# Sums of squared keys in tiles of 64 rows by 32 columns, the two row groups in two banks

**Trace summary.** One profiled execution on the slowest core, in us unless ns is written; L12 is line 12 of the kernel. 1 busy time (PEld: TensorE's weight loads), 2 busy tenths in 40 slices (PEclk: granted clock), 3 DMA queues, 4 the chain that ended last, 5 costly groups with the idle time before them and its releaser, 6 DMA issues. The chain is left out here.

```text
span 4412.2 us, 128749 instructions
## 1 busy us (share of the span) xinstructions
PE 3758.5 (85%) x50656; PEld 2377.7 (54%) x50848; DVE 3458.9 (78%) x4380; ACT 2555.3 (58%) x3985; POOL 2227.9 (50%) x2155
## 2 busy tenths in 40 slices
PE   3777777768989999999899999989899989999896
PEld 1222222246666666666666666656566666666664
DVE  5999999957777877777787778777777778777774
ACT  2444444336666666666666666666666666666663
POOL 1444344445555555555555555555555555555552
PEclk7777777789999999999999999999999999999998
DMA  1000000044444444444444444444444444444443
GB/s 34 3 3 3 3 3 3 3 110 104 108 98 103 122 110 106 96 101 110 111 102 100 101 115 116 102 104 97 118 106 101 96 101 105 118 104 101 105 99 91
DMA packets 122713, 376.62 MB, mean 85 GB/s; under 512 B 35272, under 2 KB 41040, under 8 KB 112816
## 3 DMA queue, kind: packets, MB, share of 16 engines
q1 hardware_dynamic: 122224, 368.87, 34.2%
HBM read 50.11 MB, written 4.19 MB: 12 GB/s over the span
## 5 line engine op out<-in xcount | busy, mean ns | idle before, releaser
L1228 POOL TENSOR_TENSOR pr<-pr,qinv 128x512 f32<-128x512 f32 x384 | 422.5, 1121 | 1355.3 <-DVE pr L1335 1355.3
L889 PE MATMUL ring<-xin,wqk 128*128 128x256 f32 x3072 | 742.6, 388 | 89.0 <-issue 52.1
L889 PEld LDWEIGHTS ring<-xin,wqk 128*128 128x128 f32 x3072 | 579.4, 192 | 314.5 <-issue 152.6
L1070 ACT ACTIVATE sqs<-ring 128x512 f32<-128x512 f32 x768 | 441.9, 594 | 277.8 <-PE ring L889 275.7
L303 PE MATMUL ps_y<-hc,m_ident 128*128 128x512 f32 x512 | 389.7, 904 | 231.2 <-DVE hc L534 231.2
L1116 ACT COPY prt<-ps_p 64x1024 f32<-64x1024 f32 x384 | 386.7, 1007 | 320.9 <-PE ps_p L949 318.7
L1297 DVE SCALAR_TENSOR_TENSOR sines<-ring,parq,tabs 128x512 f32<-128x512 f32 x768 | 569.4, 741 | 0.0
L1342 DVE TENSOR_REDUCE ssum<-pr 128x16 f32<-128x1024 f32 x192 | 234.0, 1219 | 389.6 <-ACT pr L1099 388.1
L1218 POOL TENSOR_TENSOR qr<-qr,moved 128x512 f32<-128x512 f32 x384 | 497.7, 1317 | 4.6 <-DMA moved<-sines 4.6
L1218 POOL TENSOR_TENSOR kr<-kr,moved 128x512 f32<-128x512 f32 x384 | 483.1, 1279 | 3.1 <-DMA moved<-sines 3.1
L447 POOL TENSOR_TENSOR dBu<-dtx,bsp 128x1024 f32<-128x1024 f32 x128 | 326.6, 2552 | 288.5 <-ACT bsp L388 164.8
(11 more groups left out here) (130 smaller groups left out, 6374.1 us busy)
## 6 DMA issues: line engine op xcount, KB each, us to landing
moved<-sines SPq DMA_DIRECT2D x1536, 128.0 KB, 2.3
vals<-vals SPq DMA_DIRECT2D x96, 768.0 KB
tabs<-in_tables SPq DMA_DIRECT2D x49, 512.0 KB, 3.5
vals<-vals SPq DMA_DIRECT2D x96, 128.0 KB
vals<-vhalo SPq DMA_DIRECT2D x96, 128.0 KB
vhalo<-vals SPq DMA_DIRECT2D x95, 128.0 KB, 2.9
wqk<-in_wqk SPq DMA_DIRECT2D x12, 512.0 KB, 4.5
wv<-in_wv SPq DMA_DIRECT2D x6, 512.0 KB, 5.4
```

Of the source, the lines that this page charges most:

```text
L889: last = nc.tensor.matmul(ps_of(job)[:, TILE * c:TILE * (c + 1)], wqk[:, kq, 4 * o + 2 * g + c, :], xin[:, b, :], start=True, stop=True)
L1070: nc.scalar.activation(sqs[:, kq, 2 * g:2 * g + 2, :], ps_of(job), ACT.Square).then_inc(squared, 1)
L1228: nc.gpsimd.tensor_tensor(v, v, factor.unsqueeze(2).broadcast_to([P, NWIN, 2 * WIN]), ALU.mult).then_inc(q_scaled, 1)
```

**Old kernel.**

| | before |
|---|---|
| median of 3 runs | 4422.34 us (4421.08 to 4442.18) |
| the profiled execution's own time | 4414.02 us |
| its span | 4412.2 us |
| TensorE matmul (PE) busy | 3758.5 us, 85% |
| TensorE weight load (PEld) busy | 2377.7 us, 54% |
| VectorE (DVE) busy | 3458.9 us, 78% |
| ScalarE (ACT) busy | 2555.3 us, 58% |
| GpSimd (POOL) busy | 2227.9 us, 50% |
| mean granted clock of TensorE | 0.937 of full speed |

**Reference program.**

```python
def l2norm(t):
    return t / jnp.maximum(jnp.linalg.norm(t, axis=-1, keepdims=True), 1e-12)
...
q, k, v = (sh(q), sh(k), sh(v))
q = l2norm(q) * qs
k = l2norm(k) * ksc
...
sim = jnp.einsum('bhwie,bhwje->bhwij', bq, bk2) * QK_SCALE
sim = jnp.where(mask, -jnp.finfo(sim.dtype).max, sim)
attn = jax.nn.softmax(sim, -1)
out = jnp.einsum('bhwij,bhwje->bhwie', attn, bv2)
```

**Modification.** The key sums now come from 64 rows each: for each of the four column groups, one product with the upper 64 rows and one with the lower 64. The two row groups write to two banks, that of the key sums and that of the query sums, each into the upper 256 columns; the query sums stay in the lower 256 columns of their own bank. So `norm_k` waits for both banks ahead of its products, `floor_k` reads two pieces of 256 columns, squares of the next unit's keys wait for the query sums too, and `turn_norm`, which releases the shared bank, waits until `floor_k` has read it.

```diff
--- before.py
+++ after.py
@@ -613,6 +613,11 @@
     return not isinstance(it, int) or 0 <= it * UNITS + k < TURNS * UNITS
 
 
+def norm_banks(k):
+
+    return sorted((bank_of(("nk", k)), bank_of(("nq", k))))
+
+
 def bank_of(job):
 
     return BANKS[job][0]
@@ -892,19 +897,22 @@
 
             def norm_k(it, k):
 
-                job = ("nk", k)
-                wait_free(pe, it, job)
-                pe.wait_ge(squared, (it * UNITS + k) * 4 + 4)
-                for half in range(2):
-                    for c in range(4):
-                        last = nc.tensor.matmul(ps_of(job)[32 * c:32 * c + 32, TILE * half:TILE * (half + 1)], ones_half[:, half, :],
-                                                sqs[:, 1, c, :], start=True, stop=True)
-                last.then_inc(full[bank_of(job)], 1)
+
+                wait_free(pe, it, ("nk", k))
+                wait_free(pe, it, ("nq", k))
+                wait_alone(pe, squared, (it * UNITS + k) * 4 + 4, spare["pe"])
+                own = norm_banks(k).index(bank_of(("nk", k)))
+                last = [None, None]
+                for c in range(4):
+                    for half in range(2):
+                        r = slice(64 * half, 64 * half + 64)
+                        last[half] = nc.tensor.matmul(ring[32 * c:32 * c + 32, norm_banks(k)[half], TILE:2 * TILE], ones_half[r, half, :],
+                                                      sqs[r, 1, c, :], start=True, stop=True)
+                last[own].then_inc(full[bank_of(("nk", k))], 1)
 
             def norm_q(it, k):
 
                 job = ("nq", k)
-                wait_free(pe, it, job)
                 for c in range(4):
                     last = nc.tensor.matmul(ps_of(job)[32 * c:32 * c + 32, 0:TILE], pick_half[:], sqs[:, 0, c, :], start=True, stop=True)
                 last.then_inc(full[bank_of(job)], 1)
@@ -1064,8 +1072,12 @@
                 job = ("qk"[kq] + str(g), s)
                 if g == 0 and s > 0:
                     wait_full(act, it, (("nq", "nk")[kq], s - 1))
+                    if kq:
+                        wait_full(act, it, ("nq", s - 1))
                 if g == 0 and s == 0 and has(it, -1):
                     wait_full(act, it - 1, (("nq", "nk")[kq], UNITS - 1))
+                    if kq:
+                        wait_full(act, it - 1, ("nq", UNITS - 1))
                 wait_full(act, it, job)
                 nc.scalar.activation(sqs[:, kq, 2 * g:2 * g + 2, :], ps_of(job), ACT.Square).then_inc(squared, 1)
 
@@ -1073,8 +1085,12 @@
 
                 job = ("nk", k)
                 wait_full(act, it, job)
+                wait_full(act, it, ("nq", k))
                 wait_from(act, inv_ready, (it * UNITS + k) * 2)
-                nc.scalar.activation(kss[:], ps_of(job), ACT.Relu, bias=small[:, 2:3]).then_inc(free[bank_of(job)], 1)
+                for half in range(2):
+                    last = nc.scalar.activation(kss[:, TILE * half:TILE * (half + 1)], ring[:, norm_banks(k)[half], TILE:2 * TILE], ACT.Relu,
+                                                bias=small[:, 2:3])
+                last.then_inc(free[bank_of(job)], 1)
 
             def invert(it, k):
 
@@ -1302,6 +1318,7 @@
 
             def turn_norm(it, k):
                 job = ("nq", k)
+                wait_taken(dve, it, ("nk", k))
                 wait_full(dve, it, job)
                 wait_from(dve, inv_ready, (it * UNITS + k) * 2)
                 nc.vector.transpose(q_turned[:], ps_of(job)[:, 0:TILE]).then_inc(free[bank_of(job)], 1)
```

**Outcome.** New time over old: 1.0172, so slower.

The changed kernel takes 4504.55 us (median of 4 runs, 4498.43 to 4510.46) against 4425.15 us before (median of 4, 4421.08 to 4442.18): a ratio of 1.0172, 95% interval 1.0141 to 1.0203, so 1.7% slower. The profiled execution has a span of 4499.9 us (4412.2 before) and a mean granted clock of 0.930 (0.937 before).

What follows compares the result with a forecast made beforehand. The prediction took TensorE to set the pace where the change acts: 0.44 us saved in each of 192 units makes 84 us, of which 60 arrive, for 4362 us, range 4330 to 4410.

Steps and rivals of the forecast that it cites:

- what the new waits cost: ScalarE's read in two pieces adds at most 0.69 us, by estimate less than half; the waits on VectorE and TensorE fit.
- The saving: Key sums on TensorE: eight tiles at once cut 0.89 to about 0.45 us, 0.44 per unit, 84 us over 192 units.
- The row that it reasoned from: Scores on TensorE, 128 tiles of 64 by 32: 1.54 us against 1.8 at four at a time, so row groups overlap at least partly.
- 60 us to arrive: Whole kernel: 60 of the 84 us saved arrive, since waits on other engines grow when TensorE gets ahead.
- the loop of VectorE, GpSimd and ScalarE around the softmax: Ahead of the softmax sum VectorE idles only 112 us per 1000, so part of the 84 us is lost there.
- The step that called TensorE's new waits free: TensorE's earlier wait for the second bank should cost nothing, as the rotation that frees it comes long before.
- the read that ends ahead of the transpose: ScalarE's read ends at 2501.55 us, VectorE's transpose starts at 2503.02, so even a doubled read fits ahead of it.
- The rival named in the prediction: Row groups don't overlap at 256 columns and new waits cost 0.15 us per unit: 4450 us; slower had chance 0.07.
- TensorE goes from task to task almost without a pause: Within a unit, where the change acts: TensorE hardly pauses between tasks and so sets the pace.

**Why the kernel became slower and the prediction was wrong.**

**The main cause is where TensorE's code falls, which the prediction did not consider.** The prediction added up the time saved in the key sums and what the new waits cost, and had no term for the instructions that the change adds. The change puts 16 instructions ahead of TensorE's loop and 14 into each pass of it (a pass is two turns, eight units). TensorE stops for lack of instructions at places 512 instructions apart in its stream. After the change one of them falls into the transposes right behind the scores, where it stops 3.04 us in each pass instead of 1.31 us in the output projection, some 20 instructions further on in the work. The kernel before with nothing but 21 semaphore increments at its very start, which put the stop at the same place, took 4503.7 us against 4416.6 us (ratio 1.0195, 1.0158 to 1.0231). The changed kernel with 491 increments at its start, which put the stop back in the projection, fell from 147.46 to 144.42 us per pass, and its layers from 3592.4 to 3528.2 us; with 512 increments the stop stood where it had been and the pass took 147.39 us. Of 89 us that the layers lost in the profiled executions, 64 are this.

**Why so few instructions make 1.7 us.** At this place, in all 168 passes of eight kernels, TensorE went on 1.26 to 1.72 us after a packet of the instruction queue had ended, whether the step took 0.22 us (no stop at all) or 4.55. Counted from the instruction 256 places ahead, TensorE goes on after nearly the same time in all eight kernels, 4.7 to 5.1 us on average: the packet starts 2.0 to 2.4 us after that instruction, takes 1.25, and 1.45 later TensorE goes on. What differs is the work in these 256 instructions. With the stop in the transposes it is 2.0 us in the changed kernel, most of it the scores, whose 128 records are gone in 1.59 us; with the stop in the projection it is 3.5 us in the kernel before, as a record of the transposes gives 0.11 us of work and one of the projection 0.23. So the block comes when it comes, and TensorE either stands or has work left until then: 5.0 less 2.0 is the stop of 3.04, 4.8 less 3.5 that of 1.31. Why the packet starts so late was not tested. In the stop shown above the DMA engines carry the swapped halves of the rotated rows (91% of them, with the instruction packet at 2.5%), which may delay its start; its own 1.25 us are hardly longer than the median of 1.15 in the layers. The Trainium skill, "Runtime: NRT & Kernel Launch", section "Instruction fetch mechanics", says that instructions arrive in blocks of 256, 16 KiB each, over a DMA queue of the sequencer's own, and that the cost of a boundary is mostly hidden. The size agrees (457 packets, 7.49 MB in the page of the profile), and the stops are two such blocks apart. Of the 17 places in a pass of the changed kernel that are whole multiples of 256 away from the stop, 12 show no step of over 0.45 us in any pass, so that most are hidden here too; at this one 3.04 us stand open in each pass.

**The stop costs twice, through the clock.** In the stop shown above the granted clock was 1.00, in the 3.5 us behind it 0.55, and the output projection took 5.20 us there instead of 3.6. A stretch at the lower level (1.2 GHz) followed in 14 of 21 passes after the change, in 17 of 21 with the 21 increments alone, in 2 of 21 before and in 1 of 21 with the stop moved back. In the 21 passes TensorE spent 133 us at the lower level after the change and 51 us before. The Trainium skill, "TensorE: Matmul & The Clock Gate", section "What's actually happening", describes a gate that halves the array's clock by how busy it has been; the trace agrees, as the drops follow the long stops and are nearly absent where these are short.

**The saving was mis-sized.** The prediction took the two row groups to overlap in full, eight products at once, and expected 0.44 us saved per unit, 84 us in all. They overlap in part: the key sums fell from 0.89 to 0.59 us of TensorE's order, 0.29 per unit, 56 us in all. The row that it reasoned from had shown as much, as the scores took 1.54 us, where by its own figures four at a time give 1.8 and eight at a time 0.9. It counted on 60 us to arrive. With waits and position equal, new sums against old ones were worth 1.25 us per pass of eight units instead of 2.4, 27 us of the layers in the profiles. Their whole times were 4488.9 and 4501.8 us, with intervals that overlap, so the 27 is not firmly resolved.

The place where the rest goes is visible, and it is not the loop of VectorE, GpSimd and ScalarE around the softmax that the prediction named. In the timeline of the changed kernel the weighing of the values waits for ScalarE's copy of the transposes, which doesn't end earlier when the key sums do:

```profile
2564.58 1.09 PE L957 MATMUL ps_p<-l_ident,pr 128*128 128x128 f32 x8
...
2565.71 2.02 ACT L1132 COPY prt<-ps_p 64x1024 f32<-64x1024 f32 x2 [0.46 <-PE ps_p L957]
...
2567.84 2.08 PE L970 MATMUL ps_p<-prt,vals 128*64 128x64 f32 x64
```

The copy ends at 2567.73 and the weighing starts at 2567.84. In such a unit the query sums with the pause behind them grew from 0.55 to 0.78 us, which takes back most of the 0.29. In the kernel with 491 increments the weighing starts 0.10 us behind the end of that copy in four of the eight units of a pass. From the start of the key sums to the weighing, two of these four take 2.23 us with the old sums and with the new, two 1.44 and 1.37; the other four fall from 1.44 to 1.17. That adds up to 1.2 us per pass, the 1.25 measured.

**The step that called TensorE's new waits free failed.** The prediction said that TensorE's earlier wait for the second bank should cost nothing. At equal position and with the old sums, the kernel with all new waits had 39 us more in its layers than the one with plain instructions in their place (4501.8 against 4468.5 us in whole times, 29 us apart when each one's late start is taken off, 33 when each is also set against the kernel before in its own measurement). The waits of ScalarE and VectorE are not it: alone they cost 6 us (ratio 1.0016, 1.0003 to 1.0030), as the prediction had judged from the read that ends ahead of the transpose. So it lies in TensorE's own part or its interplay with them. Much of it shows as longer stops without a releaser inside the scores (43.3 against 30.8 us in a stretch of 2700), which belong to the stops 512 instructions apart, as a longer wait for the gate ahead of the key sums (15.9 against 9.1), and as more time at the lower clock (78 against 37 us in 21 passes). Whether these come from the earlier bank wait or from the separate instruction that now waits for the squares was not tried and stays open.

**The ledger** of the layers, from their first product to the end of the span in one profiled execution each: 3503.6 us before; 12.9 more for 14 instructions per pass at nearly the same position; 39.0 more for the waits; 27.3 less for the new sums; 64.2 more for the position: 3592.4 us. Each is one execution, and executions of one kernel differ by up to 25 us. The one with waits and old sums was the slowest of its four, and the one with waits, new sums and 491 increments the fastest, which makes the last three terms too large. The medians of the whole times, each against its own measurement of the kernel before and less its late start, give about 6, 33, -9 and 49 us, 79 in all. So the small terms are rough, and the new sums may be worth as little as 9 us. The sign and the rank of the position are firm, since the 21 increments alone, with nothing else changed, cost 87 us in whole times.

**The rival named in the prediction was not it.** It was that row groups don't overlap and new waits cost 0.15 us per unit, 4450 us in all. The row groups do overlap in part; the waits cost about that much, 29 to 39 us in 192 units, 0.15 to 0.20 each; but the largest term was in neither forecast. The prediction said that TensorE goes from task to task almost without a pause, and asked of none of the pauses what they were. The trace of the kernel before already held the sign, in its timeline of TensorE:

```profile
2513.43 1.25 PE L973 MATMUL ring<-ot,wo 128*128 128x256 f32 x5
2515.66 2.64 PE L973 MATMUL ring<-ot,wo 128*128 128x256 f32 x11 [0.99 <-issue]
```

A group that needs nothing new is broken by 0.99 us of "issue" in the middle of its records.

**What to carry to other kernels.**

In a loop of thousands of short TensorE instructions, an edit that adds or takes instructions also moves the work that falls on the places where the stream runs dry. Here that changed the time by 2%, more than the 60 us that this edit was meant to bring. So look in the trace for idle time marked "issue" in the middle of a group, at the same instruction in each pass, and judge such an edit at more than one shift (a few increments at the start of the stream). Here the worst place for such a stop was right behind a dense stretch of short records (256 instructions in 2.0 us), and long products ahead of it hid more than half of it (3.5 us). And before counting on saved time, look at what the next instruction waits for: here the weighing waited for a copy that didn't move.

**What the runs showed of the hardware.**

- The stops of TensorE's stream in this kernel stand 512 instructions apart and keep their places under a shift by 512 (147.46 and 147.39 us per pass). A shift by 21 moved the time by 2%.
- TensorE goes on 1.26 to 1.72 us after the instruction packet has ended, in 168 of 168 passes, and 4.7 to 5.1 us on average after the instruction 256 places ahead, whether that leaves a stop of 1.0 or of 3.3 us.
- Products of tiles of 64 rows by 32 columns in different row groups overlap in part with 256 moving columns: the 16 records took 0.59 us, where half of 0.89 would be 0.45.
- 491 semaphore increments ahead of TensorE's first wait delayed its first product by 43 us, about 0.09 us each.
